# Splitting a batch's 16 destination products over three places: five in front of slot 0's sum, five behind it, six behind slot 1's sum

## The chip, the cores and the metric

The kernel runs on one core of one Trainium2 chip. The metric is the device time of one execution in microseconds (us), lower is better; where several runs are given, their median counts. A time inside a profile is counted from the start of the span of that profiled execution. The engines are TensorE (PE; its weight loads are listed as PEld), VectorE (DVE), ScalarE (ACT), GpSimd (POOL) and SyncE (SP), which here only issues DMAs. A waiting instruction holds up what is behind it on its own engine.

## The reference

A graph attention layer over 6250 nodes with 256 features and 100000 edges (sorted by destination), and behind it a feed-forward layer with 8 experts, of which each node uses the two best. Cut to what matters:

```python
# x: (6250, 256); src, dst: (100000,); 4 heads of 64
n = layernorm(x)
h = einsum('ni,hid->nhd', n, W)
e = sum(h[src] * a_src) + sum(h[dst] * a_dst)        # one number per edge and head
e = where(e > 0, e, 0.2 * e)
alpha = exp(minimum(e - segment_max(e, dst)[dst], 20))
alpha = alpha / (segment_sum(alpha, dst)[dst] + 1e-8)
x = x + segment_sum(alpha[:, :, None] * h[src], dst).reshape(6250, 256) @ W_out
t = layernorm(x)
x = x + t + sum over the 8 experts of combine[:, j] * (gelu(t @ w1[j] + b1[j]) @ w2[j] + b2[j])
```

## The kernel before

A first part writes a table of the rows h with the source part of e, and cuts the sorted edges into tiles of 128 edges, each of which belongs to one block of 125 destination nodes. The second part, which the change is in, works through the tiles in batches of 16; there are 52 batches. An iteration has 16 slots, and in iteration `it`, slot k, PE sums tile k of batch `it` (function `aggregate`, line 1117: two f32 matmuls of a one-hot matrix with the gathered rows, accumulated in one of three PSUM banks), while the engines prepare batch `it` + 1 between these sums and, from iteration 4 on, PE also does the products of the node blocks: the output product, the router and the experts. Blocks go in 17 groups of three (the last has two). A group's expert work takes three iterations, 48 steps s = 0 to 47; iteration 7 is the first with expert work. `products(p, s)` issues the block products of step s; they stand behind the slot's sum, except for the steps in `FIRST`, which stand in front of it. Steps 0, 16 and 32, those of slot 0, are in `FIRST`; steps 1, 17 and 33, those of slot 1, are not.

The destination part of e is added by PE as well: `d_of_edges` (line 1069) multiplies, for each tile of the next batch, the transposed one-hot matrix OT (bf16, 128x128, as weights) with 12 columns of d3. Which columns these are depends on the tile's block and is known only on the chip: `block_of` holds registers that `blocks_of_tiles` (line 1064) has loaded. The result goes to `D_ps`, a part of the PSUM bank `kbank`. The first half of the products waits for OT and for three signs that `kbank` is free (lines 1071 to 1076); the last product raises S["D"].

Who waits for S["D"]: DVE at slot 2, in front of the one-hot matrices of slots 12 to 15 (`onehot(it, 3)`, line 785; lines 854 and 855), behind which it sums the three parts (`front`, lines 788 to 794) and delivers eC; and SP in front of the DMAs that load OT and three small tables for the batch after (`fetch`, line 676). From eC on, a chain goes back and forth between PE (`chain`, line 1084: slots 3, 5, 7 and 9) and DVE, up to the exponentials on ACT and the products with them on DVE (`message`, line 843), which the next iteration's sums need. Slot 3's step on PE is the transpose at line 1087, in front of slot 3's sum.

What slot 0's and slot 1's sums wait for: slot 0's for `rescale` (line 836, DVE; wait at line 1112) and for a PSUM bank cleared by ACT (`evacuate`, lines 1327 to 1339; wait at line 1116); slot 1's for the bank alone. For each slot ACT copies the finished bank to SBUF (line 1336) and clears one (line 1339).

Every engine runs its instructions in the order in which the code issues them. PE's order in an iteration comes from its main loop (lines 1292 to 1303): block products of a `FIRST` step; the first half of the destination products (slot 0 only); the chain's step and the slot's sum (`edges`); the block products of another step; and `ahead` (line 1120), which before the change issues the second half of the destination products in slot 0.

Of the kernel before, what the change touches and what calls it, by code (L numbers as in the profile page):

```python
# [15 lines left out]
P = 128  # L16
# [3 lines left out]
BT = 16  # L20

def gnn_ffn_kernel(nc, x, src, dst, W, attn, W_out, rw, w1, b1, w2, b2, out):
    N, D = x.shape
    E = src.shape[0]
    H, _, DH = W.shape
    NE = rw.shape[0]
    KC = D // P
# [8 lines left out]
    NBAT = -(-max(TILES, (E + P * NB) // P) // BT)  # L37
# [32 lines left out]
    with ExitStack() as ctx:  # L70
        def sb(name, shape, dt=F32):
            return ctx.enter_context(nc.sbuf_tensor(name, shape, dt))
# [13 lines left out]
        d3 = sb("d3", [P, NB * H * 3], BF16)  # L86
# [484 lines left out]
        with ExitStack() as st:  # L571
            def s2(name, shape, dt=F32):
                return st.enter_context(nc.sbuf_tensor(name, shape, dt))
# [13 lines left out]
            D_ps = kbank[:, 0:3 * ZW]  # L587
# [8 lines left out]
            OT = s2("OT", [P, BT * P], BF16)  # L596
# [72 lines left out]
            def place(it):  # L669

                return ((it - START) // 3, (it - START) % 3 * BT) if it >= START - 3 else (None, 0)

            with nc.Block() as block:
# [384 lines left out]
                def _(pe):  # L1058
                    T = nc.tensor

                    block_of, bank_of = {}, {}

                    def blocks_of_tiles(b, half):

                        pe.wait_ge(fld[b % RING], fetched(b))
                        block_of[half] = loads(ENG.PE, tabs[0:1, b % 3, 2, 8 * half:8 * half + 8], (NB - 1) * 3 * H)

                    def d_of_edges(b, half):
                        if half == 0:  # L1070
                            pe.wait_ge(fld[b % RING], fetched(b))
                            pe.wait_ge(S["otc"], b + 1)
                            if b > 0:
                                pe.wait_ge(S["arg"], b)
                                pe.wait_ge(S["msg"], QUADS * b)
                                pe.wait_ge(S["oh"], QUADS * b - 1)
                        for j in range(8):
                            t = 8 * half + j
                            m = T.matmul(D_ps[:, t * 3 * H:(t + 1) * 3 * H], OT[:, t * P:(t + 1) * P], d3[:, bass.ds(block_of[half][j], 3 * H)],  # L1079
                                         start=True, stop=True)  # L1080
                        if half == 1:
                            m.then_inc(S["D"], 1)

                    def chain(b, k):
                        if k == 3:
                            pe.wait_ge(S["e"], b + 1)
                            T.transpose(eT_ps, eC[:, :], ident[:]).then_inc(S["eT"], 1)
                        elif k == 5:
                            pe.wait_ge(S["x1m"], b + 1)
                            pe.wait_ge(S["oh"], QUADS * b + 1)  # L1090
                            T.matmul(kbank[0:H, P:P + 2 * BT], sel[:, :], Xm[:, :, :].rearrange("p s k -> p (s k)"), start=True, stop=True).then_inc(S["X"], 1)
                        elif k == 7:
                            pe.wait_ge(S["CC"], b + 1)
                            T.matmul(kbank[0:ZW, P + 32:P + 64], selT[:, :], CC[:, :, :].rearrange("p s k -> p (s k)"), start=True, stop=True)
                            T.matmul(sc_ps, ohF[:, :], DG[:, :], start=True, stop=True).then_inc(S["CBp"], 1)  # L1095
                        elif k == 9:
                            pe.wait_ge(S["rho"], b + 1)
                            pe.wait_ge(S["oh"], QUADS * b + 2)
                            T.transpose(rT_ps, rho[:, :], ident[0:ZW, 0:ZW]).then_inc(S["rT"], 1)

                    def banks_of_tiles(b, h):

                        pe.wait_ge(fld[b % RING], fetched(b))
                        bank_of[h] = loads(ENG.PE, tabs[0:1, b % 3, 0, 8 * h:8 * h + 8], (AB - 1) * 512)

                    def aggregate(b, k):
                        t, q = b * BT + k, k // 4
                        if k % 4 == 0:
                            pe.wait_ge(S["msg"], QUADS * b + q + 1)
                            pe.wait_ge(S["oh"], QUADS * b + q + 1)  # L1110
                        if k == 0 and b > 0:
                            pe.wait_ge(S["rs"], b)
                        if t == 0:
                            pe.wait_ge(S["am"], 1)
                        elif t > 1:
                            pe.wait_ge(S["zr"], t - 1)
                        T.matmul(aggf[:, bass.ds(bank_of[k // 8][k % 8], ROW)], oh[:, (4 * b + q) % OHQ, k % 4, :], rings[b % RING][:, k, :],  # L1117
                                 start=False, stop=True, skip_group_check=True).then_inc(S["agg"], 1)

                    def ahead(it, k):  # L1120

                        if k == 0 and it + 1 < NBAT:
                            d_of_edges(it + 1, 1)
                        if k == 10 and it + 2 < NBAT:
                            blocks_of_tiles(it + 2, 1)
                        elif k == 12 and it + 2 < NBAT:
                            blocks_of_tiles(it + 2, 0)
                        elif k == 6 and 0 <= it < NBAT:
                            banks_of_tiles(it, 1)  # L1130
                        elif k == 14 and it + 1 < NBAT:
                            banks_of_tiles(it + 1, 0)

                    def edges(it, k):
                        if it + 1 < NBAT:
                            chain(it + 1, k)
                        if 0 <= it < NBAT:
                            aggregate(it, k)
# [142 lines left out]
                    def products(p, s):  # L1281

                        if p is not None and 0 <= p < GROUPS:
                            experts(p, s)
                        if p is not None and p + 1 < GROUPS:
                            if s // 6 == NE - 1 and s % 6 in (0, 2):
                                hidden(p + 1, 0, s % 6 // 2)
                            prepare(p + 1, s - behind(p + 1))
# [3 lines left out]
                    for it in range(-1, LAST):  # L1292
                        p, s0 = place(it)
                        for k in range(BT):
                            s = s0 + k
                            if s in FIRST:
                                products(p, s)
                            if k == 0 and it + 1 < NBAT:
                                d_of_edges(it + 1, 0)
                            edges(it, k)  # L1300
                            if s not in FIRST:
                                products(p, s)
                            ahead(it, k)
# [161 lines left out]
```

## Time and profile before

| | us |
|---|---|
| median of 3 runs | 1541.08 (1540.85 to 1544.62) |
| the profiled execution's own time | 1540.37 |
| its span, first to last instruction | 1538.5 |
| PE busy with matmuls | 1402.9 (91%) |
| of it slot sums, line 1117 (1664 matmuls) | 549.1 |
| of it destination products, line 1079 (832 matmuls) | 68.3 |

The profile is one execution. Lines of a timeline are: start, length, engine, line of the kernel, operation, output<-inputs, shapes, and how many instructions of the kind were joined; in brackets stands the idle time of the engine before it and what ended that. PEldq is the stream of PE's instructions that are neither matmuls nor weight loads: waits (EVENT_SEMAPHORE) and register operations. Matmuls are pipelined, so the length of a joined entry reaches past the start of the next one; where it matters, starts are compared. A stretch of a timeline joins instructions of one kind, so narrow stretches show single ones.

### The profile page before, as it was taken

The numbers are of one execution on the slowest core, as the hardware profiler recorded it, in microseconds if no ns is written. First come the engines' busy times: TensorE is split into PE (matmuls) and PEld (weight loads), VectorE is DVE, ScalarE is ACT, GpSimd is POOL, SyncE is SP. The second block draws the span as 40 slices with busy tenths as digits, with TensorE's granted clock in tenths as the row PEclk, the third lists the DMA queues.
The fourth block names the chain that finished last, engine by engine and source line by source line (L and its number), as shares of the span: only waits on it lengthen the run. The fifth ranks groups of instructions, "written<-read, shape, count | busy, mean of one in ns | idle before, by whom it ended". The sixth has DMA issues, their size and how long they took to land.

```text
span 1538.5 us, 29587 instructions
## 1 busy us (share of the span) xinstructions
PE 1402.9 (91%) x7327; PEld 1136.6 (74%) x7327; DVE 1099.0 (71%) x3031; ACT 982.8 (64%) x2505; POOL 837.0 (54%) x886
## 2 busy tenths in 40 slices
PE   5925774999999999999999999999999999999998
PEld 3823453788888888888888887878787878787887
DVE  6726765677777777777777787877777777777543
ACT  3714653676767676767667676767676767676732
POOL 1347777766656666565656565656565656560000
PEclk9966777899999999999999999999999999999999
DMA  9564654434343434343434343434434343473000
GB/s 223 143 193 120 191 144 119 136 97 127 106 126 104 126 104 125 106 120 109 120 109 119 114 116 113 118 111 116 114 110 122 101 129 98 134 90 59 1 17 18
DMA packets 89788, 174.83 MB, mean 114 GB/s; under 512 B 22455, under 2 KB 56049, under 8 KB 89593
## 3 DMA queue, kind: packets, MB, share of 16 engines
q0 software_dynamic: 40448, 111.89, 28.1%
q1 hardware_dynamic: 48071, 60.77, 13.2%
q8 instruction: 68, 1.11, 0.3%
q14 instruction: 95, 0.78, 0.2%
q10 hardware_dynamic: 1106, 0.27, 0.1%
HBM read 159.24 MB, written 14.43 MB: 113 GB/s over the span
## 4 chain that ended last, share of the span: by engine, by line
PE 74%; DVE 6%; issue 6%; ACT 4%; POOL 3%; ACTq 1%; DMA 1%; DVEq 0%; POOLq 0%
PE agg_ps L1117 24%; PE ob L1192 20%; PE hb L1146 15%; PE kbank L1079 3%; POOL ring L740 3%; PE ob L1223 2%; PE ob L1146 2%; PE ob L1258 2%; ACT acc L1336 1%; PE ob L1198 1%; DVE ring L848 1%; PE kbank L1095 1%; ACT agg_ps L1339 1%; DVE oh L785 1%; DMA ring<-table,srcE 1%
## 5 line engine op out<-in xcount | busy, mean ns | idle before, releaser
L740 POOL DMA_INDIRECT ring<-table,srcE x832 | 805.0, 968 | 500.8 <-PE agg_ps L1117 261.4
L1117 PE MATMUL agg_ps<-ring,oh 128*128 128x260 f32 x1664 | 549.1, 423 | 20.8 <-ACT agg_ps L1339 11.7
L1336 ACT COPY acc<-agg_ps x831 | 308.4, 371 | 181.2 <-PE agg_ps L1117 108.0
L1192 PE MATMUL ob<-w_sb,hT 128*125 128x256 f32 x1600 | 408.4, 380 | 1.6
L1339 ACT COPY agg_ps<-zc 128x260 f32 x832 | 316.4, 380 | 98.6 <-ACT acc L1336 3.2
L1117 PEld LDWEIGHTS agg_ps<-ring,oh 128*128 128x128 f32 x1664 | 290.1, 198 | 87.9 <-issue 57.3
L1192 PEld LDWEIGHTS ob<-w_sb,hT 128*125 128x125 f32 x1600 | 295.8, 187 | 52.8 <-issue 9.6
L848 DVE TENSOR_TENSOR ring<-ring,kbank 128x1024 f32<-128x1024 f32 x208 | 245.0, 1216 | 50.1 <-ACT ring L1358 49.9
L1368 ACT ACTIVATE hT<-hb,b_sb 128x375 f32<-128x375 f32 (+1 forms) x272 | 154.4, 568 | 147.1 <-PE hb L1146 146.0
L983 DVE SCALAR_TENSOR_TENSOR y<-ob,cmb,y 125x256 f32<-125x256 f32 x400 | 189.5, 477 | 46.8 <-PE ob L1192 43.1
L1146 PE MATMUL hb<-xTh,w1l 128*128 128x376 f32 (+1 forms) x544 | 186.2, 423 | 0.0
L785 DVE TENSOR_TENSOR oh<-kbank,relE 128x512 f32<-128x512 f32 x208 | 141.8, 682 | 48.1 <-PE kbank L1079 47.6
L1146 PE MATMUL hb<-xTh,w1h 128*128 128x376 f32 (+1 forms) x544 | 136.1, 331 | 0.0
L1146 PE MATMUL hb<-xTl,w1h 128*128 128x376 f32 (+1 forms) x544 | 136.0, 331 | 0.0
L1146 PEld LDWEIGHTS hb<-xTh,w1l 128*128 128x128 f32 x544 | 102.1, 191 | 15.8 <-issue 1.0
L1079 PEld LDWEIGHTS kbank<-d,OT 128*128 128x128 bf16 x832 | 58.8, 98 | 53.0 <-issue 34.6
L1146 PEld LDWEIGHTS hb<-xTl,w1h 128*128 128x128 f32 x544 | 97.2, 188 | 0.0
L1146 PEld LDWEIGHTS hb<-xTh,w1h 128*128 128x128 f32 x544 | 97.0, 189 | 0.0
L1079 PE MATMUL kbank<-d,OT 128*128 x832 | 68.3, 175 | 27.7 <-DVE oh L785 15.2
L748 POOL TENSOR_TENSOR rstd<-mv,root_ 125x3 f32<-125x3 f32 (+1 forms) x17 | 14.8, 873 | 115.4 <-DVE mv L914 115.3
L1368 ACT ACT_TABLE_LOAD x50 | 64.2, 1283 | 1.3 <-issue 0.4
L485 PE MATMUL bank<-wcat,xnT 128*125 128x264 f32 x200 | 54.6, 396 | 5.4 <-DVEq L324 2.9
(271 smaller groups left out, 1370.3 us busy)
## 6 DMA issues: line engine op xcount, KB each, us to landing
OT<-relb_d SPq DMA_DIRECT2D x52, 512.0 KB
ring<-table,srcE POOLq DMA_INDIRECT x832
y<-in_x_dram SPq DMA_DIRECT2D x50, 125.0 KB
out_dram<-y SPq DMA_DIRECT2D x50, 125.0 KB
table<-hrow SPq DMA_DIRECT2D x25, 227.5 KB
acc<-in_x_dram SPq DMA_DIRECT2D x2, 1568.0 KB
acc<-in_L_ffn_w_dram SPq DMA_DIRECT2D x1, 2048.0 KB, 14.1
w_sb<-in_L_ffn_w_dram SPq DMA_DIRECT2D x1, 2048.0 KB
```

Of the source, the lines that this page charges most:

```text
L485: m = T.matmul(bank[2 + b % 3][0:Q, 0:WIDE], xnT[:, b % 2, k, :], wcat[:, k, :], start=k == 0, stop=k == KC - 1)
L740: pool.indirect_dma_start(out=rings[b % RING][:, k, :], out_offset=None, in_=table[:, :], in_offset=bass.IndirectOffsetOnAxis(ap=srcE[:, t ...
L785: v.tensor_tensor(oh[:, (4 * b + q) % OHQ], iota_ps.unsqueeze(1).to_broadcast([P, 4, P]), relE[:, t0:t0 + 4].unsqueeze(2).to_broadcast([P, ...
L848: v.tensor_tensor(m, m, al.to_broadcast([P, 4, H, DH]), ALU.mult).then_inc(S["msg"], 1)
L983: v.scalar_tensor_tensor(y[0:Q, u, i, :], o[0:Q, 0:D], cmb[0:Q, u, i, e:e + 1], y[0:Q, u, i, :], ALU.mult, ALU.add).then_inc(S["ya"], 1)
L1079: m = T.matmul(D_ps[:, t * 3 * H:(t + 1) * 3 * H], OT[:, t * P:(t + 1) * P], d3[:, bass.ds(block_of[half][j], 3 * H)], start=True, stop=True)
L1117: T.matmul(aggf[:, bass.ds(bank_of[k // 8][k % 8], ROW)], oh[:, (4 * b + q) % OHQ, k % 4, :], rings[b % RING][:, k, :], start=False, stop= ...
L1146: t = T.matmul(out_, a, b_, start=j == 0, stop=j == len(terms) - 1)
L1192: t = T.matmul(o[0:Q, 0:D], hT[:, e % 2, f, cols], w2_sb[:, e, f, :], start=f == 0, stop=f == KC - 1)
L1336: A.copy(accf[:, bass.ds(row_of[h][k % 8], ROW)], aggf[:, bass.ds(closed[h][k % 8], ROW)]).then_inc(S["ev"], 1)
L1339: A.copy(aggf[:, bass.ds(coming[h][k % 8], ROW)], zc[:, 0:1].to_broadcast([P, ROW])).then_inc(S["zr"], 1)
L1368: A.activation(hT[:, e % 2, f, 0:w], hbank[f][:, 0:w], ACT.Gelu, bias=b1_sb[:, e, f:f + 1]).then_inc(S["gl"], 1)
```

## The change

The destination products of batch `it` + 1 are given by a list of tiles instead of a half. In slot 0 the first five are issued in front of the sum and five behind it, in slot 1 the last six behind the sum and in front of slot 1's block products. Before, slot 0 had eight in front of its sum and eight behind, and slot 1 none. The waits stay with the first product and S["D"] with the last.

```diff
-                    def d_of_edges(b, half):
-                        if half == 0:
+                    def d_of_edges(b, tiles):
+                        if tiles[0] == 0:
                             pe.wait_ge(fld[b % RING], fetched(b))
...
-                        for j in range(8):
-                            t = 8 * half + j
-                            m = T.matmul(D_ps[:, t * 3 * H:(t + 1) * 3 * H], OT[:, t * P:(t + 1) * P], d3[:, bass.ds(block_of[half][j], 3 * H)],
+                        for t in tiles:
+                            m = T.matmul(D_ps[:, t * 3 * H:(t + 1) * 3 * H], OT[:, t * P:(t + 1) * P], d3[:, bass.ds(block_of[t // 8][t % 8], 3 * H)],
                                          start=True, stop=True)
-                        if half == 1:
+                        if tiles[-1] == BT - 1:
                             m.then_inc(S["D"], 1)
...
-                        if k == 0 and it + 1 < NBAT:
-                            d_of_edges(it + 1, 1)
                         if k == 10 and it + 2 < NBAT:
...
                             if k == 0 and it + 1 < NBAT:
-                                d_of_edges(it + 1, 0)
+                                d_of_edges(it + 1, range(0, 5))
                             edges(it, k)
+                            if k in (0, 1) and it + 1 < NBAT:
+                                d_of_edges(it + 1, range(5, 10) if k == 0 else range(10, BT))
                             if s not in FIRST:
                                 products(p, s)
                             ahead(it, k)
```

## Rows read from the trace of the kernel before

**Rows 1.** The page, part 1: PE and its weight loads.

```profile
PE 1402.9 (91%) x7327; PEld 1136.6 (74%) x7327; DVE 1099.0 (71%) x3031; ACT 982.8 (64%) x2505; POOL 837.0 (54%) x886
```

**Rows 2.** Stretches: length, PE, PEld, DVE, ACT, POOL busy us (xcount), clock, DMA, GB/s.

```profile
346.00:1140.00 794.00, 782.19 (x4203) 644.95 (x4203) 612.23 (x1692) 550.40 (x1384) 479.48 (x499) 1.00 0.40 115
270.30:273.40 3.10, 3.07 (x14) 2.10 (x15) 1.45 (x4) 1.52 (x5) 2.19 (x4) 0.50 0.50 149
```

**Rows 3.** Timeline of PE around slot 0, a first third: start us, us, line.

```profile
604.98 0.70 PE L1117 MATMUL agg_ps<-ring,oh 128*128 128x260 f32 x2
606.05 0.70 PE L1117 MATMUL agg_ps<-ring,oh 128*128 128x260 f32 x2
606.59 1.03 PE L1192 MATMUL ob<-w_sb,hT 128*125 128x256 f32 x4
```

**Rows 4.** Timeline of PE's weight loads there, in narrow stretches.

```profile
604.65 0.10 PEld L1079 LDWEIGHTS kbank<-d,OT 128*128 128x128 bf16 x1
605.30 0.39 PEld L1079 LDWEIGHTS kbank<-d,OT 128*128 128x128 bf16 x5
605.70 0.10 PEld L1079 LDWEIGHTS kbank<-d,OT 128*128 128x128 bf16 x1
605.93 0.10 PEld L1079 LDWEIGHTS kbank<-d,OT 128*128 128x128 bf16 x1
```

**Rows 5.** PE's waits, by line: count, ns min/median/max, first and last start.

```profile
L1112 PEldq EVENT_SEMAPHORE  x1: 51/51/51, 604.7 to 604.7; - x1
L1116 PEldq EVENT_SEMAPHORE  x1: 51/51/51, 604.8 to 604.8; - x1
L1215 PEldq EVENT_SEMAPHORE  x1: 51/51/51, 634.3 to 634.3; - x1
```

**Rows 6.** Timeline of PE, second third: a sum with its weight load hidden.

```profile
635.01 0.60 PE L1117 MATMUL agg_ps<-ring,oh 128*128 128x260 f32 x2
```

**Rows 7.** DVE, then L1087's weight load, in a second third.

```profile
634.36 0.69 DVE L785 TENSOR_TENSOR oh<-kbank,relE 128x512 f32<-128x512 f32 x1 [1.43 <-PE kbank L1079]
635.65 0.22 DVE L794 SCALAR_TENSOR_TENSOR eC<-dsum 128x64 f32<-128x64 f32 x1
636.32 0.11 PEld L1087 LDWEIGHTS kbank<-ident,eC 128*64 128x64 f32 x1
```

**Rows 8.** The same of a last third.

```profile
738.55 0.23 DVE L794 SCALAR_TENSOR_TENSOR eC<-dsum 128x64 f32<-128x64 f32 x1
739.64 0.11 PEld L1087 LDWEIGHTS kbank<-ident,eC 128*64 128x64 f32 x1
```

**Rows 9.** The same of a first third.

```profile
607.70 0.69 DVE L785 TENSOR_TENSOR oh<-kbank,relE 128x512 f32<-128x512 f32 x1
608.99 0.22 DVE L794 SCALAR_TENSOR_TENSOR eC<-dsum 128x64 f32<-128x64 f32 x1
609.27 0.11 PEld L1087 LDWEIGHTS kbank<-ident,eC 128*64 128x64 f32 x1 [0.17 <-DVE eC L794]
```

**Rows 10.** Timeline of PE, second third near the end: products close up.

```profile
1177.14 0.34 PE L1079 MATMUL kbank<-d,OT 128*128 x8
```

**Rows 11.** Timelines of DVE and POOL: the first variance and its root.

```profile
244.41 0.17 DVE L914 SCALAR_TENSOR_TENSOR mv<-stat,mv 125x3 f32<-125x3 f32 x1
260.38 0.90 POOL L748 TENSOR_TENSOR rstd<-mv,root_ 125x3 f32<-125x3 f32 x1
```

**Rows 12.** PE's products, then L1087's weight load, at half clock.

```profile
271.36 0.41 PE L1079 MATMUL kbank<-d,OT 128*128 x8
273.37 0.13 PEld L1087 LDWEIGHTS kbank<-ident,eC 128*64 128x64 f32 x1 [0.41 <-DVE eC L794]
```

**Rows 13.** Timelines of ACT and PE at the end of a last third.

```profile
676.71 0.38 ACT L1336 COPY acc<-agg_ps  x1 [0.38 <-PE agg_ps L1117]
679.85 0.38 ACT L1339 COPY agg_ps<-zc 128x260 f32 x1
680.36 0.70 PE L1117 MATMUL agg_ps<-ring,oh 128*128 128x260 f32 x2
```

## The prediction

> **What bounds the kernel now.** I read the page first: TensorE (PE) is busy for 91% of the span, more than any other engine [rows 1]. The table of stretches then says where: from 346 to 1140 us PE works 782 of 794 us at the full clock, 2.4 GHz, while up to about 290 us there are stretches at 1.2 GHz (granted clock 0.50) [rows 2]. So what shortens PE's line of work in the long middle shortens the kernel, unless the next engine in the chain is already late. A group of three blocks takes three iterations of 16 slots; I call these its first, second and last third. Between iterations 7 and 50, the ones with experts beside the edges and another batch to come, there are 15 first, 15 second and 14 last thirds.
>
> The timeline around slot 0 of one first third shows what the change touches: slot 0's sum at 604.98, slot 1's sum at 606.05, the next block product (L1192) at 606.59 [rows 3]. The weight loads between them show the pace of the destination products [rows 4]. Behind slot 0's sum five loads fit into 0.39 us. The sixth comes at 605.70, the eighth at 605.93, so the last three go at 0.115 us each, and slot 1's sum follows 0.12 later. While a sum keeps the array busy (0.54 us, from 606.05 to 606.59) the stream gets some five products ahead; then the array runs dry and follows the stream. Waits that stand as instructions of their own go through the same stream: from the eighth load at 604.65 to slot 0's sum at 604.98 it is 0.33, one step of 0.115 and two waits (L1112, L1116) of about 0.107 [rows 3 to 5].
>
> **The change part by part.** The products, their operands and their count stay; no DMA, copy or wait is added. Three things move.
>
> 1. Five instead of eight ahead of slot 0's sum. The sum's turn in the stream comes three steps sooner: 3 x 0.115 = 0.345 us. In the four second thirds with the order of the last groups the eight are already close up [rows 10]; there the sum can't come sooner than the fifth product ends, and I count 0.20.
>
> 2. Five instead of eight behind slot 0's sum. Those are the quick five; the three slow ones go: another 0.345.
>
> 3. Six behind slot 1's sum, which are new there. From a sum to its sixth product it is 0.72 (604.98 to 605.70) [rows 3, 4]; then comes the block product of slot 1, which needs no register but has a wait of its own in the stream (such as L1215 in a second third [rows 5]). No row shows that passage: it lies between a quick product (0.34 / 8 = 0.04 [rows 10]) and the two-wait passage (0.33); I take 0.11, a wait's price, since one wait stands there. Before, the block product came 0.54 after the sum. So it comes 0.72 + 0.11 - 0.54 = 0.29 later (0.22 to 0.51). Besides, its first weight load is no longer hidden under a long product: a sum behind products takes 0.70, one behind a block product 0.60 [rows 3, 6], so 0.10 more (0 to 0.10).
>
> Sum for one third in which PE is last: -0.345 - 0.345 + 0.29 + 0.10 = -0.30 us (-0.47 to -0.08). There is a second way to it: the stream runs the same instructions in either order and is busy all through; before, slot 1's sum (0.54) stood behind its last step, now one product and one wait stand there.
>
> What is late next is the chain that the products feed. When the last of them is done, VectorE (DVE) builds the one-hot for slots 12 to 15, sums the three parts, and delivers eC, for which PE waits with the transpose of slot 3 (L1087). The last product moves: -0.345 for slot 0's sum, then 0.72 to where slot 1's sum now starts (the place of the old sixth product), 0.72 to the sixth product behind it, against 0.95 before (604.98 to 605.93): +0.15. PE is at L1087 0.30 sooner, so 0.45 of slack is used. How much there is depends on the third:
> - Last third: eC is done at 738.78, the load is at 739.64 [rows 8]. A load that waits for eC follows it by 0.06 (609.21 to 609.27 [rows 9]), so the slack is 0.80. It is enough: -0.30 stays.
> - Second third: the one-hot starts on PE's products (idle 1.43), eC is done at 635.87, the load at 636.32 [rows 7]: slack 0.39. It lacks 0.06, so -0.24 stays. In the four late ones -0.16.
> - First third: the load waits for eC already (idle 0.17), and the one-hot at 607.70 comes long after the last product (605.93), with no idle time marked before it [rows 4, 9]. DVE is on the router's weights and on y until then. Nothing of this moves, so PE only waits longer: 0.
>
> Middle and end: 14 x 0.30 + 11 x 0.24 + 4 x 0.16 = 4.2 + 2.6 + 0.6 = 7.5 us gained.
>
> The start has its own price. Up to iteration 6 the sums stand alone, and at half clock a sum takes about twice 0.54. The last product now stands behind one sum more: about 1.08 - 0.345 = 0.75 us later, and there PE does wait for eC (idle 0.41 at 273.37) although the products go close up (eight in 0.41) [rows 12]. In the batches up to about 240 us this lies under GpSimd: the first group's variance is ready at 244.58, but its root runs on POOL at 260.38, behind the gathers [rows 11], so 15.8 us cover it; uncovered it would cost up to 6 x 0.75 = 4.5. Behind 260 us one batch is left, at 269 to 293 us: I count +0.75.
>
> The waits that the products are moved past: slot 0's and slot 1's sums wait for nothing that the products release. SyncE's next load of OT waits for the last product, 0.15 us later than now, and isn't needed before slot 10.
>
> Forecast: -7.5 + 0.75 = -6.7 us (rounded down), from 1540.37 to 1533.7 for the profiled execution, which is 0.7 below the median of 1541.08; against the median, 1534.4.
>
> **The rivals.**
>
> *Slower: the pace does not depend on what stands between.* If the five quick products behind a sum are not owed to the sum, cutting the groups wins nothing, and the third boundary remains: one wait 0.115 and one bare weight load 0.10 in each of 29 thirds, 6.2 us, with 0.75 at the start: 1548.0. It decides where more than four further of the six products behind slot 1's sum go at 0.115 instead of 0.04. The row speaks against it: behind the sum exactly the first five are quick. The Trainium skill has a rule that would lead there ("TensorE: Matmul & The Clock Gate", section "Architectural detail: the array is 16× 32×32, not 1× 128×128"): TensorE's queue holds 64 instructions and weight loads are pulled ahead of running products. By it all eight would be queued while a sum runs and none would be slow, before or after. The trace disagrees: three of eight come at 0.115 us.
>
> *No change: ScalarE holds the gain back.* Slot 15's sum waits for a bank that ACT clears: cleared at 680.23, sum at 680.36 [rows 13]. If ACT's line from slot 11 on did not move with PE, all that was won would be waited off there: 1541.08 + 0.75 = 1541.8. Against it: ACT's copy at 676.71 had itself been idle for 0.38 us, waiting for a sum of PE, which is more than 0.30.
>
> *Faster: first thirds gain too.* If DVE's line before eC were pulled by something that comes sooner, 15 x 0.30 = 4.5 more: 1529.9. Against it: what DVE does there is tied to the batch before.
>
> **How the numbers follow.** A measurement tells about 0.3% from no change, 4.6 us: 1536.5 and 1545.7. Forecast (1531 to 1538): 0.66, of which a tenth lies over 1536.5. First thirds too: 0.08. Held back by ACT: 0.18. Slower: 0.08. Faster 0.59 + 0.08 = 0.67; same 0.07 + 0.18 = 0.25; slower 0.08. The range takes in the fastest case and the unchanged one: 1529.5 to 1542.
>
> **What would show it.** In the changed profile: slot 0's sum 0.345 nearer to the first product; slot 1's sum 0.72 behind slot 0's (1.07 before); five quick products and a slow sixth behind slot 1's sum; the block product 0.83 behind that sum, its first product drawn out by 0.10; L1087 with a mark of waiting for eC of about 0.4 in first thirds, a small one in second, none in last. Wrong would be: six slow products behind slot 1's sum (the slower rival), longer waits of slot 15's sum on ACT (the unchanged one), or L1087 late in last thirds.

## The result, and the profile after

The changed kernel takes 1534.58 us (median of 10 runs, 1531.04 to 1536.21), the kernel before, beside it, 1542.61 (10 runs): a ratio of 0.9943, 95% interval 0.9931 to 0.9955. Forecast was 1534.4 against 1541.08, 6.7 us less; it became 8.0 less. The profiled execution takes 1533.74 us, its span is 1531.9.

PE was busy for 1402.9 us of the old span [rows 1] and is busy for as long in the shorter one; from 346 to 1140 us it works as densely as before [rows 2]. The page, part 1, and the same stretch:

```profile
PE 1404.0 (92%) x7327; PEld 1132.4 (74%) x7327; DVE 1098.5 (72%) x3031; ACT 982.6 (64%) x2505; POOL 835.2 (55%) x886
346.00:1140.00 794.00, 781.90 (x4236) 642.79 (x4236) 616.74 (x1701) 555.89 (x1402) 484.06 (x504) 1.00 0.40 116
```

In the same 794 us there are 4236 matmuls where there were 4203. A first third (batch 20, as in [rows 3]); timeline of PE, then DVE's rescale, then the weight load of the transpose of slot 3 (the changed kernel's line 1086 is line 1087 of before, 1078 is 1079, 1116 is 1117, 1189 is 1192, 1195 is 1198, 1338 is 1339; 785, 794 and 841 are the same in both):

```profile
604.90 0.41 PE L1078 MATMUL kbank<-d,OT 128*128 x5
605.55 0.70 PE L1116 MATMUL agg_ps<-ring,oh 128*128 128x260 f32 x2 [0.24 <-ACT agg_ps L1338]
606.28 0.70 PE L1116 MATMUL agg_ps<-ring,oh 128*128 128x260 f32 x2
606.82 0.33 PE L1078 MATMUL kbank<-d,OT 128*128 x6
607.10 1.10 PE L1189 MATMUL ob<-w_sb,hT 128*125 128x256 f32 x4
...
604.77 0.44 DVE L841 TENSOR_TENSOR agg_ps<-agg_ps,sc 128x260 f32 x1 [0.35 <-ACT agg_ps L1338]
...
610.09 0.11 PEld L1086 LDWEIGHTS kbank<-ident,eC 128*64 128x64 f32 x1 [0.41 <-DVE eC L794]
```

Slot 1's sum is 0.73 behind slot 0's (1.07 before [rows 3]), the block product 0.82 behind slot 1's sum (0.54 before). Nothing of it is left at the transpose: it waits for eC for 0.41 us, where it waited for 0.17 [rows 9]. A second third (PE, DVE, the load) and a last third (PE, the loads of the six products, DVE, the load):

```profile
633.67 0.70 PE L1116 MATMUL agg_ps<-ring,oh 128*128 128x260 f32 x2
634.39 0.70 PE L1116 MATMUL agg_ps<-ring,oh 128*128 128x260 f32 x2
635.37 0.41 PE L1195 MATMUL ob<-ident,xn 125*128 125x125 f32 x2
635.30 0.69 DVE L785 TENSOR_TENSOR oh<-kbank,relE 128x512 f32<-128x512 f32 x1 [1.55 <-PE kbank L1078]
636.60 0.23 DVE L794 SCALAR_TENSOR_TENSOR eC<-dsum 128x64 f32<-128x64 f32 x1
636.91 0.11 PEld L1086 LDWEIGHTS kbank<-ident,eC 128*64 128x64 f32 x1
```

```profile
735.54 0.70 PE L1116 MATMUL agg_ps<-ring,oh 128*128 128x260 f32 x2
736.26 0.70 PE L1116 MATMUL agg_ps<-ring,oh 128*128 128x260 f32 x2
737.24 1.10 PE L1189 MATMUL ob<-w_sb,hT 128*125 128x256 f32 x4
736.59 0.61 PEld L1078 LDWEIGHTS kbank<-d,OT 128*128 128x128 bf16 x6
738.61 0.23 DVE L794 SCALAR_TENSOR_TENSOR eC<-dsum 128x64 f32<-128x64 f32 x1
739.26 0.11 PEld L1086 LDWEIGHTS kbank<-ident,eC 128*64 128x64 f32 x1
```

In the second third eC is ready at 636.83 and its load goes at 636.91: used up. In the ten other early second thirds (iterations 8 to 38) the load does wait for eC, with PEld idle for 0.04 to 0.10 us, but the transpose still starts 0.17 to 0.18 behind the matmul before it, as in the kernel before. In one of them eC is ready at 714.16:

```profile
713.94 0.22 DVE L794 SCALAR_TENSOR_TENSOR eC<-dsum 128x64 f32<-128x64 f32 x1
714.21 0.11 PEld L1086 LDWEIGHTS kbank<-ident,eC 128*64 128x64 f32 x1
714.27 0.27 PE L1086 MATMUL kbank<-ident,eC 128*64 128x128 f32 x1
```

In the last third eC is ready at 738.84, 0.42 ahead of the load: slack is left, as [rows 8] had promised.

Which thirds gave what is seen best from the time between the first destination product of one batch and that of the next, worked out from the two timelines (sums over iterations 7 to 49; the granted clock was 1.00, 2.4 GHz, in both). The last row is the time from the first product of iteration 50, the fifteenth second third, to the end of the span; the five rows add up to the two spans, 1538.5 and 1531.9:

| | before | after | difference |
|---|---|---|---|
| 15 first thirds | 420.09 | 419.86 | -0.23 |
| 14 second thirds | 357.92 | 353.28 | -4.64 |
| 14 last thirds | 342.62 | 337.69 | -4.93 |
| first product of iteration 7 | 292.88 | 296.38 | +3.50 |
| from iteration 50 on | 125.04 | 124.72 | -0.32 |

From iteration 7 on the gain is 10.1 us: on the mean 0.31 in the eleven early second thirds, 0.37 in the four late ones (iterations 41, 44, 47 and 50) and 0.35 in a last third. The start is 3.5 us longer in these two executions.

### The profile page after: what moved, and what is told of

It reads as the page before. It is cut to its first block, busy times and chain, and to the rows that moved or that the text cites. A ratio compares the mean times of both kernels' runs of the same rounds, so it can differ in the third digit from the quotient of the medians.

```text
span 1531.9 us, 29587 instructions
## 1 busy us (share of the span) xinstructions
PE 1404.0 (92%) x7327; PEld 1132.4 (74%) x7327; DVE 1098.5 (72%) x3031; ACT 982.6 (64%) x2505; POOL 835.2 (55%) x886
## 3 DMA queue, kind: packets, MB, share of 16 engines
q8 instruction: 68, 1.11, 0.3%
## 4 chain that ended last, share of the span: by engine, by line
PE 68%; DVE 8%; issue 7%; ACT 5%; POOL 3%; ACTq 1%; DMA 0%; DVEq 0%; POOLq 0%
PE agg_ps L1116 22%; PE ob L1189 19%; PE hb L1143 14%; POOL ring L740 3%; PE ob L1220 2%; ACT acc L1335 2%; PE ob L1143 2%; PE ob L1255 2%; PE ob L1195 2%; ACT agg_ps L1338 1%; DVE ring L848 1%; PE kbank L1078 1%; PE kbank L1094 1%; DVE oh L785 1%; ACT hT L1367 1%
## 5 line engine op out<-in xcount | busy, mean ns | idle before, releaser
L1116 PE MATMUL agg_ps<-ring,oh 128*128 128x260 f32 x1664 | 558.8, 429 | 19.1 <-ACT agg_ps L1338 14.0
L1116 PEld LDWEIGHTS agg_ps<-ring,oh 128*128 128x128 f32 x1664 | 293.5, 201 | 82.4 <-issue 52.4
L1078 PEld LDWEIGHTS kbank<-d,OT 128*128 128x128 bf16 x832 | 51.9, 98 | 57.2 <-issue 36.0
L1078 PE MATMUL kbank<-d,OT 128*128 x832 | 56.7, 172 | 27.3 <-DVE oh L785 14.6
```

## The experiments

**5/5/6 from iteration 7 on alone, and up to iteration 6 alone.** 5/5/6 is the changed order, 8 and 8 the one before. Is the start's 3.5 us the price of the change, or of that execution?

```diff
-                            if k == 0 and it + 1 < NBAT:
-                                d_of_edges(it + 1, range(0, 5))
+                            one, two, three = (5, 10, BT) if it >= START else (8, BT, BT)
+                            if k == 0 and it + 1 < NBAT:
+                                d_of_edges(it + 1, range(0, one))
                             edges(it, k)
-                            if k in (0, 1) and it + 1 < NBAT:
-                                d_of_edges(it + 1, range(5, 10) if k == 0 else range(10, BT))
+                            if k == 0 and it + 1 < NBAT and two > one:
+                                d_of_edges(it + 1, range(one, two))
+                            if k == 1 and it + 1 < NBAT and three > two:
+                                d_of_edges(it + 1, range(two, three))
```

> 5/5/6 only from iteration 7 on (where experts run beside the edges); iterations -1 to 6 keep 8 and 8 in slot 0. If the gain comes from the second and last thirds and the start costs something of its own, this is the fastest order of the two parts: 9 to 10 us below the kernel before (1532 to 1533 against 1542), and 1 to 3 below the changed kernel. If the start's cost in the changed kernel's profile (3.4 us at the first first third, 2.1 of it there before a moved product ran) was only chance, it equals the changed kernel: 1534.5.

> 5/5/6 only up to iteration 6, 8 and 8 from iteration 7 on. Prediction's step: the batch at 269 to 293 us pays 0.75 us and the ones before it nothing, so +0.75 against the kernel before. The changed kernel's profile suggests more: that batch took 3.4 us longer, because TensorE's granted clock stayed at half for longer; by that, +1.5 to +3.5. If both are wrong and POOL covers all: 0.

The first: 1530.69 us against 1541.73, ratio 0.9930 (0.9916 to 0.9943). The second, with `it < START` in the condition: 1541.00, ratio 0.9990 (0.9981 to 0.9999), so no loss by the order at the start. The thirds of the first are those of the changed kernel (419.56, 352.99 and 337.46); the second has those of the kernel before (420.20, 358.13, 342.65). So the gain lies in second and last thirds and nowhere else. It is 11.0 us by the first kernel's median, more than the 9 to 10 expected.

**Both again, side by side.** The changed kernel (1534.58) and the kernel with 5/5/6 from iteration 7 on alone (1530.69) were timed on different occasions. They lie 3.9 us apart, as if the order at the start cost that much; the kernel with 5/5/6 at the start alone shows no loss.

> The changed kernel, beside the one with 5/5/6 from iteration 7 on alone, on one chip and with shared runs of the kernel before. What is open: whether 5/5/6 in iterations -1 to 6 costs anything. The prediction's step says 0.75 us more than the other kernel; the medians taken on different occasions say 3.9 (1534.6 against 1530.7); the kernel with 5/5/6 only at the start says nothing or a gain (-0.7). In the profiles the first expert iteration begins between 292.9 and 296.4 us with either order, and follows the granted clock between 250 and 290 us.

> 5/5/6 from iteration 7 on, 8 and 8 before, again: some 1530.7 if its level holds, and the difference to the changed kernel is the start's price (0.75 by the prediction's step).

1531.90 (ratio 0.9947, 0.9933 to 0.9960) and 1530.16 (0.9926, 0.9912 to 0.9939). The start's price is 1.7 us here, with intervals that overlap (0.9933 to 0.9939 lies in both); 3.9 on different occasions, -0.7 alone. It isn't settled beyond that: somewhere from a small gain to some 4 us, and 0.75 lies in it. Why it is hard to see: the first product of iteration 7 comes at

| order up to iteration 6 | first product of iteration 7 in the profiled executions (us) |
|---|---|
| 8 and 8 | 292.88 (before), 294.18, 295.68, 293.62 |
| 5/5/6 | 296.38 (changed), 294.19, 290.94 |

With one and the same order it scatters by 2.8 and by 5.4 us. Stretches of PE in the kernel before and in the changed kernel (columns as in [rows 2]):

```profile
274.00:277.40 3.40, 3.40 (x26) 2.91 (x26) 1.77 (x7) 1.72 (x5) 2.49 (x4) 1.00 0.58 175
277.40:287.50 10.10, 9.21 (x26) 6.77 (x25) 7.53 (x30) 5.41 (x18) 7.47 (x8) 0.50 0.39 104
```

```profile
258.20:292.00 33.80, 25.01 (x85) 18.35 (x86) 20.28 (x53) 12.76 (x37) 23.16 (x24) 0.50 0.38 107
```

Before, the clock was at 2.4 GHz for 3.4 us from 274 on and for good from 287.5; in the changed kernel's profile it stayed at 1.2 GHz until 292. The kernel with the old order at the start that began at 294.18 has no such interval either. In all ten profiles of this case the granted clock stays at 1.00 from some moment between 285.0 us (the changed kernel's second profile) and 292.2 us (its first) on, and the first product of iteration 7 comes 4.2 to 6.0 us after that moment, the later the later the moment is, without an exception. The first product thus goes with the clock, and neither the moment nor the product is sorted by the order at the start. Which of the two draws the other is not shown. That the order caused the 3.5 us is not shown either, and the same order with 290.94 speaks against it.

**5/5/6 in first thirds alone** (condition `it >= START and (it - START) % 3 == 0`).

> 5/5/6 only in the 15 first thirds, 8 and 8 everywhere else. Theory: PE waits for eC at line 1087 there, whatever the order, so 0.0 us (within 0.5) against the kernel before, with the wait at line 1087 longer by some 0.2 us a third. The rival in which first thirds gain too: -4.5 us.

1542.08 against 1541.73, ratio 0.9999 (0.9990 to 1.0008): nothing, as said. PE's load for the transpose waits longer, and that is all (a weight load of a first third):

```profile
611.85 0.11 PEld L1086 LDWEIGHTS kbank<-ident,eC 128*64 128x64 f32 x1 [0.38 <-DVE eC L794]
```

**All 16 in front at the start, 5/5/6 from iteration 7 on** (`(5, 10, BT) if it >= START else (BT, BT, BT)`).

> 5/5/6 from iteration 7 on, and all 16 products in front of slot 0's sum up to iteration 6. At the start the last product is on the path (PE waits for eC), so what is in front of it counts: with no sum in front, it ends about 0.5 us sooner than with 8 and 8 and 1.2 sooner than with 5/5/6. If only the batch at 269 us is uncovered: 0.5 below the kernel with 5/5/6 from iteration 7 on alone. If the clock's window decides the start, anything from 0 to 3 us.

1530.41 us, ratio 0.9928 (0.9915 to 0.9942), beside 1530.69 with 8 and 8 at the start on the same occasion: 0.3 less, which can't be told from nothing. By the medians either is faster than both kernels of the case; against the changed kernel timed beside it, 5/5/6 from iteration 7 on alone was 1.7 us faster, with intervals that overlap.

**No register step, in either order.** Is the 0.115 us the stream's register step, and does a sum in between help only because of it? This is what the slower rival hung on. The edit, in the product's third operand alone (the rest of the line is left out):

```diff
-d3[:, bass.ds(block_of[t // 8][t % 8], 3 * H)]
+d3[:, 0:3 * H]
```

> The kernel before's order (8 and 8), but every destination product takes d3's first 12 columns, so no register step stands in front of it; the destination part of e is then wrong, and all else is done as before. Theory (the 0.115 us pace is the instruction stream's register step): behind slot 0's sum all eight follow close up, slot 1's sum comes 0.3 to 0.35 us sooner, slot 0's sum too where the products were slow; 0.5 to 0.65 us less in each second and last third, some 15 us in all (about 1527), nothing in first thirds. Rival (the pace belongs to the products themselves): 0.

> The same fixed columns with the order 5/5/6; the destination part of e is wrong here too. Theory: with no slow steps to hide, cutting into three wins nothing and the third boundary costs a bare weight load (0.07 in the changed kernel's profile) and a wait of its own (0.1): 2 to 5 us slower than the fixed-column kernel with 8 and 8, so the sign of the change turns round. Rival (a sum in between helps by itself): faster than that kernel by several us, as 5/5/6 is with registers.

With 8 and 8: 1516.97 us, ratio 0.9825 (0.9804 to 0.9846). With 5/5/6: 1522.08, ratio 0.9861 (0.9845 to 0.9878). Timelines of PE in a last third, first 8 and 8, then 5/5/6:

```profile
651.82 0.36 PE L1078 MATMUL kbank<-d,OT 128*128 128x12 bf16 x8
652.03 0.69 PE L1116 MATMUL agg_ps<-ring,oh 128*128 128x260 f32 x2
652.56 0.35 PE L1078 MATMUL kbank<-d,OT 128*128 128x12 bf16 x8
652.76 0.69 PE L1116 MATMUL agg_ps<-ring,oh 128*128 128x260 f32 x2
653.28 1.03 PE L1189 MATMUL ob<-w_sb,hT 128*125 128x256 f32 x4
```

```profile
653.78 0.28 PE L1078 MATMUL kbank<-d,OT 128*128 128x12 bf16 x5
653.92 0.69 PE L1116 MATMUL agg_ps<-ring,oh 128*128 128x260 f32 x2
654.44 0.27 PE L1078 MATMUL kbank<-d,OT 128*128 128x12 bf16 x5
654.57 0.69 PE L1116 MATMUL agg_ps<-ring,oh 128*128 128x260 f32 x2
655.09 0.30 PE L1078 MATMUL kbank<-d,OT 128*128 128x12 bf16 x6
655.25 1.11 PE L1189 MATMUL ob<-w_sb,hT 128*125 128x256 f32 x4
656.19 0.60 PE L1116 MATMUL agg_ps<-ring,oh 128*128 128x260 f32 x2
```

Without registers all eight go close up in front of and behind slot 0's sum: from the first product to the block product it is 1.46 us (653.28 - 651.82) where a last third of the kernel before needed about 2.3. And the order's sign turns: 5/5/6 is now 5.1 us slower, since the products hide nothing (from the first product to the block product it is 1.47 us here, 655.25 - 653.78) and the third boundary costs a bare weight load (1.11 instead of 1.03). Its last product, and with it eC, comes later too: in the early second thirds L1086's load waits 0.18 for eC, which makes the transpose 0.03 late. By thirds it is +0.18 in a second and +0.10 in a last one (2.49 and 1.34 us over 14 each), 0.29 in the 15 first thirds together: 4.1 us. In the two profiles the start is 0.5 longer (first product of iteration 7 at 295.75 and 296.25); the other half us of the medians is not traced. So the register step is the cause of the pace, and the sums' help is that the stream catches up during them. The gain against the kernel before (24.8 us) is more than the 15 expected: I had counted the slow products behind slot 0's sum and too few in front of it. In the mean of ten second thirds the sum comes 0.27 us behind the first product, before 1.04.

## Why the prediction was right

- **The bound and the place.** PE is the bound in second and last thirds, DVE's line to eC in first ones: -4.64, -4.93 and -0.23 us, and zero by the kernel with first thirds alone.
- **Step 1, 0.345 in front of slot 0's sum.** In the mean of ten thirds each the sum moves from 1.04 to 0.69 us behind the first product (second) and from 0.57 to 0.22 (last): 0.35 twice. In first thirds it moves only 0.26: there it meets a release that the products had covered. DVE's rescale ends at 605.21 and the sum comes at 605.55, 0.34 later, about the length of the two-wait passage (0.33 [rows 3 to 5]); it is 0.34 to 0.38 in twelve of the fifteen first thirds. The mark at the sum names ACT's clearing at 604.97, which is for the next bank: sum and rescale wait for the same count of cleared banks, and that was reached at 604.54, before the rescale began. It costs nothing, because the transpose waits anyway. The prediction had not looked at this wait. In the four late second thirds the step brought 0.22 to 0.34, not 0.20.
- **Step 2, another 0.345.** From sum to sum it is 0.72 to 0.73 in all three examples, as put. What it was before varies: in the mean of ten it came down by 0.36 in second and by 0.39 in last thirds, and in the four late second thirds by 0.42.
- **Step 3, 0.29 and 0.10 given back.** From slot 1's sum to the block product the three examples have 0.82, 0.98 and 0.98, where 0.83 was put; the sixth product and the one wait behind it vary, and the mean of ten is 0.86, 0.88 and 0.86. So 0.32 to 0.35 is given back where 0.29 was put. The bare load is cheaper than put: before the expert's output product the four go in 1.10 instead of 1.03 [rows 3], 0.07, and the transposes of a second third in 0.41 instead of 0.38, 0.03. Together the measured terms give -0.35 - 0.36 + 0.35 + 0.03 = -0.33 for a second and -0.35 - 0.39 + 0.32 + 0.07 = -0.35 for a last third, where -0.30 was put.
- **The slack of eC.** In last thirds enough, as put. In second thirds the term was mis-sized: -0.24 was put in the eleven early ones for want of 0.06, and -0.31 came on the mean. I had taken the slack at the weight load, which before went 0.17 ahead of its transpose; now it goes 0.05 ahead of it (714.21 and 714.27) without making it late, so about 0.1 more can be used. In the four late ones -0.16 was put and -0.37 came (-0.32 to -0.42): eC had more slack there before (0.52 to 0.66 from eC to the load, 0.43 to 0.44 in the early ones), and nothing waits for it now. And the last product moved by less than 0.15 (one-hot to first product 2.14 before, 634.36 - 632.22, and 2.25 after, 635.30 - 633.05: 0.11). That the load's slack is used up held: ten of the eleven early loads wait.
- **The sum.** Middle and end gave 10.1 us where 7.5 was put: 0.07 too little in each early second third, about 0.2 in each late one, 0.05 in a last one, and 0.2 in all the first thirds together.
- **The start.** The transpose of the batch at 269 us came 0.73 later behind the first product (4.30 before, 5.03 after), as the 0.75 said. What the start costs in the end is not settled (above). That the total fits so well, 1534.58 against 1534.4, is partly luck: the kernel before was 1.5 us slower beside it, the gain in the middle and at the end was put 2.6 too small, and the 8.0 that came in the medians leaves some 2 us of loss where 0.75 was put for the start.

The rivals: the slower one fell by the gain and by the fixed columns. The one with ACT fell by the gain too, since 0.31 to 0.37 came through on the mean where PE is last, and 0.7 to 1.0 without registers; and slot 15's sums, where it would show, do not wait longer: PE's idle time before them is 4.06 us before and 3.97 after, over iterations 7 to 50. First thirds gained nothing.

## What to carry to other kernels

Where small matmuls take an operand by register, read the spacing of their weight loads: if some are close up behind a long matmul and the rest evenly spaced, the engine's instruction stream is the bound, and what counts is how much long work stands behind the stream's last slow step; spread them so that the stream catches up under long work, or do without registers. Here that was worth three times as much, 24.8 against 8.0 us, but in kernels that leave out the tiles' own columns; a kernel that does without registers and computes the right e was not built. Ask in each stage who is late next: a third of the places gained nothing, because another engine's chain had no slack. Look at the slack where the waiting engine really stops, at the matmul and not at its weight load.

## What the runs showed of the hardware

A 128x12 product with its 128x128 bf16 weight load starts 0.025 to 0.04 us after the one before it when the column is fixed (eight within 0.36, whose last alone takes some 0.17); with a column from a register it starts 0.115 after it once the stream's lead is used up. So the register step, not the load of the weights, sets the time there. The granted clock varies between executions even late: the second profile of the changed kernel has two intervals of 3.4 us at half clock where PE is busy throughout (columns: length, PE, clock, DMA, GB/s), and its last thirds take 340.77 us instead of 337.69. Ahead of both PE was at the router's products, which have 8 columns each (1207.31 to 1209.39 us); the changed kernel's first profile has the same products at the full clock. Both profiles with fixed columns have one such interval, from 1354.9 and from 1358.9 us on.

```profile
1210.00:1213.40 3.40, 3.40 (x11) 0.50 0.14 39
1288.50:1291.90 3.40, 3.40 (x11) 0.50 0.21 60
```
